# Softmax attention with transposed q and k projections, SBUF placement and four-head units

## The edit

q and k are projected transposed: the weights, with the norm's factors multiplied in once, are the stationary operand, and a group of 128 channels (four heads' first or second halves) of all 176 tokens is the result. Of the 192 input channels 128 go in one full product and 64 in a half product; the two half products of a group lie on different row halves. There are four groups per batch, the keys of all three heads first, and v is projected once for all heads. VectorE and GpSimd turn the groups in that layout, and 36 SBUF to SBUF transfers per batch, issued on the SyncE queue, place q and k where the score products read them, k in both row halves. The transposes of q and k and the copies behind them are gone. The scores come in six slots of four heads, two on each row half in turn, over three PSUM banks; transposes of the weights run two slots behind and weighing three slots behind. The maximum comes out negated, without an operation for its sign. The weighing products have 176 columns instead of 88. The experts' early weights come in ten parts between the placements instead of two, and the residual rows are written in four parts during the attention instead of after it. Routing's last parts for a group of batches move half a pair later.

The lines added, cut to the core:

```diff
+            def place(b, n):
+
+                g, u = GROUPS[n], b % 2
+                sp.wait_ge(s_rot, NGR * b + n + 1)
+                wait(sp, s_sc2, NPU * (b - 1))
+                for e in range(2):
+                    for half in range(2):
+                        to = slice(HD * e + 32 * half, HD * e + 32 * half + 32)
+                        if g == NKV:
+                            for h in range(NKV):
+                                sp.dma_start(kT[to, u, h, :], rot[32 * h:32 * h + 32, n % 2, half, :]).then_inc(s_placed[g], 16)
+                        else:
+                            for m in range(2):
+                                lo = HD * e + 32 * m
+                                sp.dma_start(qT[to, u, g, m, :], rot[lo:lo + 32, n % 2, half, :]).then_inc(s_placed[g], 16)
+
             orow = out.rearrange("b t d -> t b d")
+            Hv = H[:].rearrange("p (b h) d -> p b h d", h=2)
...
+            def residual_rows(b):
+
+                sp.wait_ge(s_hadd, 2 * b + 8)
+                for h in range(2):
+                    n = min(T, KEEP - T * h)
+                    sp.dma_start(orow[T * h:T * h + n, b:b + 4, :], Hv[0:n, b:b + 4, h, :]).then_inc(SM["base"], 16)
+
+            for b in range(B):
+                for n in range(NGR):
+                    place(b, n)
+                if b == 2:
+                    sp.wait_ge(s_x3, B)
+                    sp.wait_ge(s_rs2, B)
+                if 2 <= b < 2 + NEARLY:
+                    lo, hi = (b - 2) * EW3, (b - 1) * EW3
+                    sp.dma_start(wgu[:, lo:hi], a["wgu"][:, lo:hi]).then_inc(SM["we"], 16)
+                if b in (6, 10, 14):
+                    residual_rows(b - 6)
+            residual_rows(B - 4)
 
             sp.wait_ge(SM["count"], 1)
...
+            def rotate(b, n):
+
+                w = KW if GROUPS[n] == NKV else QW * 1
+                pool.wait_ge(s_turn, NGR * b + n + 1)
+                if n >= 2:
+                    pool.wait_ge(s_placed[GROUPS[n - 2]], PLACED[GROUPS[n - 2]] * (b + 1))
+                else:
+                    wait(pool, s_placed[GROUPS[n + 2]], PLACED[GROUPS[n + 2]] * b)
+                k = n % 2
+                pool.tensor_tensor(rot[0:w, k, 0, :], turn_c[0:w, k, 0, :], turn_s[0:w, k, 1, :], ALU.add)
+                pool.tensor_tensor(rot[0:w, k, 1, :], turn_c[0:w, k, 1, :], turn_s[0:w, k, 0, :], ALU.add).then_inc(s_rot, 1)
 
...
+            def exponent(b, s):
+
+
+                w = (T, S)[s // NKV]
+                if s >= 2:
+                    wait_apart(act, s_tp, NPART * b + last_part(s - 2))
+                elif not isinstance(b, int) or b:
+                    wait_apart(act, s_tp, NPART * (b - 1) + last_part(NPU + s - 2))
+                for e in range(2):
+                    wait_apart(act, s_shift, NUNIT * b + 2 * s + e + 1)
+                    for m in range(2):
+                        ins = act.activation(pr[:, s % 2, e, m * w:(m + 1) * w], sc3[0:T, (2 * s + e) % 3, m * w:(m + 1) * w], ACT.Exp,
+                                             bias=shift[:, s % 2, e, m:m + 1], accum_out=den[:, s % 2, e, m:m + 1])
+                    ins.then_inc(s_pr, 1)
+
+            def pT_copy(b, s, part=0):
+
+                q = last_part(s) - 1 if s < NKV else last_part(s) - 2 + part
+                act.wait_ge(s_tp, NPART * b + q + 1)
+                if q < 4:
+                    wait(act, s_pv, NPU * (b - 1) + (6, 5, 5, 6)[q])
+                else:
+                    act.wait_ge(s_pv, NPU * b + (0, 0, 0, 0, 1, 2, 3, 4, 4)[q])
+                act.copy(pT[:, PBUF[q], :], PT2[0:T, 0:2 * S]).then_inc(s_pT, 1)
+
+            def oT_copy(b, s):
+
+                j, g = s // NKV, s % NKV
+                act.wait_ge(s_pv, NPU * b + s + 1)
+                if g == 0:
+                    wait(act, s_wo, 2 * b - 1 + j)
+                act.copy(oT[:, j, 2 * g:2 * g + 2, :], o_bank[:, 0:S].rearrange("p (m t) -> p m t", m=2)).then_inc(s_oT, 1)
 
...
+            def rope(b, n):
+
+                x, w, k = (1, KW, n % 2) if GROUPS[n] == NKV else (0, QW, n % 2)
+                dve.wait_ge(s_proj, NGR * b + n + 1)
+                wait(dve, s_rot, NGR * b + n - 1)
+                src = proj[0:w, :, 0:S]
+                dve.tensor_tensor(turn_c[0:w, k], src, turn[0:w, x, 0, :].unsqueeze(1).broadcast_to([w, 2, S]), ALU.mult)
+                dve.tensor_tensor(turn_s[0:w, k], src, turn[0:w, x, 1:3, :], ALU.mult).then_inc(s_turn, 1)
+
+            def peak(b, s):
+
+                w = (T, S)[s // NKV]
+                dve.wait_ge(s_sc2, NPU * b + s + 1)
+                for e in range(2):
+                    src = sc3[0:T, (2 * s + e) % 3, 0:2 * w].rearrange("p (m t) -> p m t", m=2)
+                    dve.tensor_reduce(shift[:, s % 2, e], src, AX, ALU.max, negate=True).then_inc(s_shift, 1)
+
+            def share(b, s):
+
+                j, k = s // NKV, s % 2
+                w = (T, S)[j]
+                dve.wait_ge(s_pr, NUNIT * b + 2 * s + 2)
+                ch.link(dve.reciprocal(rden[:, k], den[:, k]))
+                p = pr[:, k, :, 0:2 * w].rearrange("p e (m t) -> p e m t", m=2)
+                over = lambda e: rden[:, k, e].unsqueeze(3 - j).broadcast_to([T, 2, w] if j else [T, 2, 2, w])
+                for e in range(2) if j else (slice(0, 2),):
+                    dve.tensor_tensor(p[:, e], p[:, e], over(e), ALU.mult).then_inc(s_pn, 1)
 
...
+            def project2(b, u, n):
+
+                g = GROUPS[n]
+                lo, w = NKV * QW if g == NKV else g * QW, KW if g == NKV else QW
+                for c in range(2):
+                    pe.matmul(proj[0:w, c, 0:S], w3[:, c, lo:lo + w], xrT[:, u, c, :], start=True, stop=False, skip_group_check=True)
+
+            def project2_halves(b, u, n):
+
+                g = GROUPS[n]
+                lo, w = NKV * QW if g == NKV else g * QW, KW if g == NKV else QW
+                pe.matmul(proj[0:w, 0, 0:S], w3[KH:128, 2, lo:lo + w], xrT[KH:128, u, 1, :], start=False, stop=True,
+                          skip_group_check=True)
+                pe.matmul(proj[0:w, 1, 0:S], w3[0:KH, 2, lo:lo + w], xrT[0:KH, u, 0, :], start=False, stop=True,
+                          skip_group_check=True).then_inc(s_proj, 1)
+
+            def values(b, u):
+
+                lo = NKV * QW + KW
+                for c in range(2):
+                    pe.matmul(proj[0:T, c, 0:VW], xrT[:, u, c, c * T:(c + 1) * T], w3[:, c, lo:lo + VW], start=True, stop=False,
+                              skip_group_check=True)
+
+            def values_halves(b, u):
+
+                lo = NKV * QW + KW
+                pe.matmul(proj[0:T, 0, 0:VW], xrT[KH:128, u, 1, 0:T], w3[KH:128, 2, lo:lo + VW], start=False, stop=True,
+                          skip_group_check=True)
+                pe.matmul(proj[0:T, 1, 0:VW], xrT[0:KH, u, 0, T:S], w3[0:KH, 2, lo:lo + VW], start=False, stop=True,
+                          skip_group_check=True).then_inc(s_vproj, 1)
+
+            def masks(b, s):
+
+                w = (T, S)[s // NKV]
+                wait(pe, s_pr, NUNIT * b + 2 * s - 1)
+                for e in range(2):
+                    dst = sc3[0:T, (2 * s + e) % 3, 0:2 * w].rearrange("p (m t) -> p m t", m=2)
+                    pe.matmul(dst[:, :, w - T:w], ident_b[:], causal_b[:].unsqueeze(1).broadcast_to([T, 2, T]),
+                              start=True, stop=False, skip_group_check=True)
+
+            def scores2(b, u, s):
+                j, g = s // NKV, s % NKV
+                w = (T, S)[j]
+                if s == 0:
+                    pe.wait_ge(s_placed[NKV], PLACED[NKV] * (b + 1))
...
+                if s < NKV:
+                    pe.wait_ge(s_placed[g], PLACED[g] * (b + 1))
+                for m in range(2):
+                    for e in range(2):
+                        lo = HD * e
+                        ins = pe.matmul(sc3[0:T, (2 * s + e) % 3, m * w:(m + 1) * w], qT[lo:lo + HD, u, g, m, j * T:(j + 1) * T],
+                                        kT[lo:lo + HD, u, g, 0:w], start=False, stop=m == 1, skip_group_check=True)
                 ins.then_inc(s_sc2, 1)
...
+            def transpose_p(b, s, part=0):
+                j = s // NKV
+                q = last_part(s) - 1 if j == 0 else last_part(s) - 2 + part
+                pe.wait_ge(s_pn, NPART * b + q + 1)
+                wait(pe, s_pT, NPART * b + q)
+                for n in range(4):
+                    e, lo = (n // 2, (n % 2) * T) if j == 0 else (part, (n % 2) * S + (n // 2) * T)
+                    ins = pe.transpose(PT2[0:T, n * T:(n + 1) * T], pr[:, s % 2, e, lo:lo + T], ident[0:T, 0:T])
                 ins.then_inc(s_tp, 1)
 
...
+            def weigh(b, u, s):
+
+                j, g = s // NKV, s % NKV
+                q = last_part(s) - 1
+                pe.wait_ge(s_pT, NPART * b + q + 1)
+                wait(pe, s_oT, NPU * b + s)
+                for blk in range(j + 1):
+                    for e in range(2):
```

(185 more changed lines are left out.)

398 lines of the change are left out of this document (117 added, 281 removed).

## The computation

```python
NQ, NKV, HD, REP = 12, 3, 64, 4                  # 12 query heads, 4 to each of 3 key heads
qkv = rms_norm(x, norm1_w) @ w_qkv                # x: (16, 175, 192)
q, k, v = jnp.split(qkv, [NQ * HD, (NQ + NKV) * HD], axis=-1)
q, k = apply_rope(q, cos, sin), apply_rope(k, cos, sin)
scores = jnp.einsum('bhqd,bhkd->bhqk', q, k) / jnp.sqrt(jnp.float32(HD))
scores = jnp.where(causal[None, None], scores, jnp.finfo(scores.dtype).min)
attn = jax.nn.softmax(scores, axis=-1)
out = jnp.einsum('bhqk,bhkd->bhqd', attn, v)
h = x + out.transpose(0, 2, 1, 3).reshape(B, S, NQ * HD) @ w_out
```

## The kernel as it stood

| what | value |
| --- | --- |
| median of 3 executions | 1110.23 us (1109.04 to 1117.18) |
| the profiled execution | 1108.02 us, span 1106.2 us |
| mean granted TensorE clock | 0.951 |
| busy in the span: TensorE / VectorE / ScalarE / GpSimd | 86% / 57% / 41% / 38% |
| stretch 400 to 500 us: TensorE / VectorE / ScalarE / GpSimd busy | 100.00 / 75.69 / 57.43 / 43.19 us |
| stretch 800 to 830 us: TensorE busy | 0.46 us |

### Profiler output for the unedited kernel

How to read it: one execution, slowest core, us unless ns; L and a number is a source line. 1 busy time by engine, 2 the same in 40 slices (tenths; PEclk the granted TensorE clock), 3 DMA queues, 4 the chain that set the end, 5 groups by cost and what they waited for, 6 DMA issues and landing times.

```text
span 1106.2 us, 24126 instructions
## 1 busy us (share of the span) xinstructions
PE 956.8 (86%) x6808; PEld 687.7 (62%) x6809; DVE 632.6 (57%) x2132; ACT 450.2 (41%) x1666; POOL 425.2 (38%) x569
## 2 busy tenths in 40 slices
PE   0049989999999999999999999999508999999994
PEld 0038878888677777777776777777404655555552
DVE  4477844555676787868785587877432333233231
ACT  3121211211455555555554455555203444444441
POOL 3146852423422234444442344443331333333333
PEclk9999988999999999999996899999758999999997
DMA  3421244000050000000000000000245222222320
GB/s 100 131 83 49 59 114 168 0 0 0 2 215 1 2 7 11 9 8 11 11 11 7 5 11 11 11 11 12 56 121 166 43 43 44 41 42 43 45 36 4
DMA packets 40464, 48.16 MB, mean 44 GB/s; under 512 B 10011, under 2 KB 37136, under 8 KB 39524
## 3 DMA queue, kind: packets, MB, share of 16 engines
q1 hardware_dynamic: 24452, 34.68, 9.9%
q0 software_dynamic: 14784, 11.86, 6.5%
q10 hardware_dynamic: 1152, 0.80, 0.3%
HBM read 31.60 MB, written 17.26 MB: 44 GB/s over the span
## 4 chain that ended last, share of the span: by engine, by line
PE 58%; DMA 21%; issue 6%; DVE 6%; SPq 5%; POOL 2%; POOLq 1%; ACT 1%; DVEq 0%; ACTq 0%
DMA out<-ys,stream_rows 18%; PE proj L1452 12%; PE bank L1474 10%; PE bank L1516 6%; PE bank L1496 5%; PE bank L1370 4%; PE bank L1483 4%; PE bank L1347 4%; PE proj L1459 3%; PE proj L1393 3%; PE bank L1470 2%; SPq L377 2%; PE proj L1382 2%; SPq L440 2%; PE bank L1533 1%
## 5 line engine op out<-in xcount | busy, mean ns | idle before, releaser
L632 POOL DMA_INDIRECT out<-ys,stream_rows x60 | 92.8, 1547 | 192.2 <-DVE ys L1305 150.4
L556 POOL TENSOR_TENSOR rot<-rope_c,rope_s 88x320 f32<-88x320 f32 x96 | 82.3, 857 | 201.7 <-DVE rope_s L1113 199.6
L1452 PE MATMUL proj<-wqkv,xrT 96*88 96x384 f32 x384 | 146.6, 506 | 0.7 <-ACT xrT L711 0.7
L732 ACT ACTIVATE pr<-bank,shift 88x88 f32<-88x88 f32 (+1 forms) x384 | 137.1, 365 | 18.6 <-DVE shift L1123 18.5
L1474 PE MATMUL bank<-qkT 64*88 64x88 f32 (+1 forms) x768 | 126.8, 293 | 0.0
L741 ACT COPY pT<-bank 88x352 f32<-88x352 f32 (+1 forms) x160 | 67.1, 420 | 138.2 <-PE bank L1483 137.6
L1121 DVE TENSOR_REDUCE mx<-bank 88x2 f32<-88x352 f32 (+1 forms) x160 | 77.3, 483 | 59.5 <-PE bank L1474 52.9
L1474 PEld LDWEIGHTS bank<-qkT 64*88 64x88 f32 x768 | 87.0, 156 | 19.9 <-issue 6.4
L1305 DVE TENSOR_SCALAR ys<-bank,wv_ 128x192 f32<-128x192 f32 x60 | 25.1, 418 | 125.1 <-DMA out<-ys,stream_rows 124.4
L1132 DVE TENSOR_TENSOR pr<-pr,rden 88x352 f32<-88x352 f32 (+1 forms) x160 | 79.9, 499 | 6.0 <-DVE rden L1130 0.6
L1665 PEld LDWEIGHTS bank<-wdn,hT 128*128 128x128 f32 x360 | 56.8, 189 | 41.6 <-issue 41.6
(11 more groups left out here) (201 smaller groups left out, 1929.5 us busy)
## 6 DMA issues: line engine op xcount, KB each, us to landing
stream_rows<-rows_d SPq DMA_DIRECT2D x60, 98.0 KB, 1.9
wgu<-in_wgu SPq DMA_DIRECT2D x2, 2880.0 KB, 13.7
wdn<-in_wdn SPq DMA_DIRECT2D x2, 2304.0 KB, 11.8
wgu<-in_wgu SPq DMA_DIRECT2D x2, 1728.0 KB, 8.5
X<-in_x SPq DMA_DIRECT2D x4, 750.0 KB
all_scores<-scores_d SPq DMA_DIRECT2D x4, 488.3 KB
H<-sorted_d SPq DMA_DIRECT2D x8, 132.0 KB
out<-H SPq DMA_DIRECT2D x1, 1056.0 KB
```

What stands on the lines that cost most here:

```text
L556: pool.tensor_tensor(rot[:, c % 2, 0:QKW], rope_c[:, c % 2], rope_s[:, c % 2], ALU.add)
L632: pool.indirect_dma_start(out=out.rearrange("b t d -> (b t) d"), out_offset=bass.IndirectOffsetOnAxis(ap=xg[:, slot, D:D + 1].bitcast(I32) ...
L732: ins = act.activation(pr[:, k % 2, n * w:(n + 1) * w], SC2[k % 2][0:T, n * w:(n + 1) * w], ACT.Exp, bias=shift[:, k % 2, n:n + 1], scale= ...
L1452: ins = pe.matmul(proj[0:T, g, 0:GW], xrT[:, u, k, j * T:(j + 1) * T], wqkv[:, k, g, :], start=k == 0, stop=k == 1)
```

## On the chip

Run time went up by 1.3%.

The changed kernel takes 1125.85 us (1121.19 to 1131.07) against 1110.54 us before, a ratio of 1.0127 with an interval of 1.0067 to 1.0188: slower by about 15 us, or 1.3%, where 99 us less had been forecast. The profiled execution took 1131.07 us, its span is 1128.8 us and the mean granted clock 0.894, against 0.951 before.

The account below looks back on a forecast made before the run. TensorE was taken to bound the attention; a batch falls from 31.2 to about 25 us, 6.2 saved times 16 is 99 us. With 8 to 10 us won and 10 given back elsewhere, 1110 becomes about 1011 us, range 978 to 1048.

Parts of the forecast that it names:

- TensorE bounds the stage, and its work shrinks from 31.2 to about 23 us a batch: Attention: TensorE, busy in all 31.2 us of a batch, would need about 23 us; VectorE falls to about 20.
- The score passes: Attention scores: passes of 0.21 us for 176 columns, alternating between row halves, overlap and save 3 of 7.9 us a batch.
- The 0.5 us from half as many weighing passes: Attention's weighing on TensorE: half as many passes save 0.5 us a batch.
- A slot's loop takes 3.7 to 4.3 us, a batch about 25: Attention slot: scores, maximum, two exponentials, sums and next slot's masks take 3.7 to 4.3 us; 6.2 us saved a batch.
- TensorE's time a batch is the sum of its passes, priced as before: Attention on TensorE: savings priced at old pass times, 9.5 becoming about 7.8 for overlap, leave about 23 us a batch.
- the 2 allowed for: Attention batch: put at about 25 us, with TensorE needing about 23 us of it.
- Some routing moves behind the last batch, as part of 10 us given back: Attention's ends: the first batch's wait for its placement and routing moved behind the last batch give back 10 us.
- 36 placement transfers are hidden: Placement of q and k: 36 transfers a batch at 0.37 us of issue, so 13 us, hidden.
- 8 to 10 us won ahead of the experts, 10 given back at the start and the end: Earlier residual rows remove 8 to 10 us of the 15.75 us block ahead of the experts; 10 us given back.
- The way to slower that the forecast named: Slot round trips between ScalarE, VectorE and TensorE exceed 5.4 us, placement queue stalls behind expert weights: 1131 us; slower 0.04.

## Afterwards

### Why the prediction was wrong

The main cause: TensorE and VectorE took turns instead of overlapping. In each slot (the work of one group of four heads, six to a batch) VectorE put the maximum of the new scores ahead of the normalising and the rotary turn, whose inputs were ready earlier, and TensorE needed those two before it could transpose, project and score again. With the same instructions and only this order changed, the kernel took 1078.3 us instead of 1125.9, so 47.5 us of the 115 us between forecast and result; with the routing product of even batches, which scores the experts, moved three slots later as well, 1046.1 us.

- **TensorE bounds the stage, and its work shrinks from 31.2 to about 23 us a batch.** Right as to the work, and as to the bound only where the clock stayed full. With VectorE's new order and the clock at 1.00, two early batches, before the routing's counts join, took 24.9 us each with TensorE busy for 22.6. In the changed kernel itself TensorE did not bound the stage: it was busy for 82% of ten batches in the middle. The score passes gained somewhat more than forecast, 0.21 to 0.11 us for 176 columns, now that they alternate between the row halves. The 0.5 us from half as many weighing passes did not come: 36 passes at 0.12 us are 4.5 us, against 3.9 before.
- **A slot's loop takes 3.7 to 4.3 us, a batch about 25.** This step failed. The forecast's loop was scores, maximum, exponentials and masks, with transposes and copies "on the way"; normalising and the rotary turn were not in it, nor the order in which VectorE takes its work. The loop that ran, in one slot of the trace, was scores, maximum 0.95 us, normalising 1.1, turn 0.9, then TensorE's projection and masks: 5.13 us from one score product to the next, and 32.96 us a batch. With VectorE's order changed, the same two score products lie 3.33 us apart.
- **TensorE's time a batch is the sum of its passes, priced as before.** The second failed step, and half of the miss within a batch. The forecast kept the clock of the kernel before, which stood at 0.97 through an attention with TensorE busy for 99% of it. In the kernel after, with pauses of 5.98 us a batch, the clock was 0.87 and the busy time 26.98 us instead of the forecast 23. Against 25 us, a batch lost about 4 us to pauses beyond the 2 allowed for and about 4 to longer passes. With VectorE's order changed, and then the routing product moved too, the pauses fell from 5.98 to 4.56 and 3.28 us a batch, and the clock of the stage rose from 0.87 to 0.89 and 0.93. The sum of the pauses does not settle the clock, though: with the routing product alone moved they fell to 4.65 us and the clock stayed at 0.87, and with extra products in the pauses they fell to 4.18 us, at a clock of 0.86 and a time of 1143.8 us. Which pauses count was not separated.
- **Some routing moves behind the last batch, as part of 10 us given back.** Incomplete: what routing costs inside the batches was not in the sum. Within even batches TensorE stood up to 2.6 us for VectorE's reading of the counts, 15.6 us in all. Moving the routing product alone took the kernel to 1107.8 us, 18.1 us less, with the attention shorter by 15.8 us; on top of the new order it gave 32.3 us.
- **36 placement transfers are hidden.** Right for the batches, at a wrong price. They were put at 0.37 us each and took 0.59 us of issue in the median, yet with 16 of them instead of 36 the kernel took 1129.7 us and a batch 33.2 us.
- **8 to 10 us won ahead of the experts, 10 given back at the start and the end.** Near: the gap ahead of the experts fell from 42.7 to 28.9 us, and the first scores came 12.3 us later.
- **The way to slower that the forecast named** was slots over 5.4 us plus a stalled placement queue, 32.5 us a batch and 1131 us. The first half happened (a batch's 32.96 us are 5.49 a slot), the second did not, so that its figure comes near the measured one is in part luck. For slots as long as these, 4 in 100 was too small a chance.

What stays open: the 35 us between 1046 us, with both edits, and the forecast 1011. A batch in that run still has 1.3 us more of pauses and 1.4 us more of busy time than forecast, at a clock of 0.93. Its TensorE waits for ScalarE's copies (20.1 us), the normalised weights (14.2), the exponentials (13.9) and placements (3.1); these were not separated further.

### What to carry to other kernels

When a change makes one engine's work smaller, the bound can pass to the loop between the engines. Write down, for each engine, the order in which it takes its operations, and follow one loop from a product to the next of its kind: an operation whose inputs are ready belongs ahead of one that must still wait. Pauses of TensorE can cost twice, once as waits and once as slower passes behind them, so check the granted clock of the stretch before adding up passes.

### What the hardware showed that was not expected

- The clock fell behind short pauses. In the run with VectorE's new order, waits of at most 1.5 us each, in five rows of 1 us with TensorE busy for 0.17 to 0.59 of them, were followed by about six at 0.50, the lower level (1.2 GHz). The Trainium skill, "TensorE: Matmul & The Clock Gate", section "A second HAM failure mode: psum-queue depth-cycling", tells of a kernel in which TensorE idles briefly between groups of products, often enough that the clock swings between its two levels; the trace agrees, with rows at 1.00 and at 0.50 in turn, and in the changed kernel 0.87 over ten batches in which TensorE was busy for 82% of the time.
- An SBUF to SBUF transfer of 22 KB held SyncE's queue for 0.59 us in the median (0.51 to 0.60 in one batch), while seven of the eight 98 KB writes of blank rows before took 0.33 to 0.37 us each. Issue doesn't go by bytes here. The Trainium skill, "DMA: Bandwidth & Descriptors", section "Rules for kernel authors", advises to coalesce many small transfers, since below 64 KB they are mostly overhead; the trace agrees as far as issue goes, although in the batches this overhead was hidden.
